# One block for all eight phases, a new buffer order in the long cross attention, and latent rows ahead of the scores

### What does this kernel compute?

```python
x = x + _L0_xattn_ref(_layernorm(x), ctx_1024, ctx_1024, ...)   # causal cross attention: 64 queries, so 64 keys
x = x + _L0_attn_ref(_layernorm(x), ...)                        # gated state space layer
x = x + _L0_ffn_ref(_layernorm(x), ...)                         # attention over batches, then 8 experts, top 2
x = x + _L1_xattn_ref(_layernorm(x), ctx_1024, ctx_1024, ...)   # long cross attention: all 1601 keys
x = x + _L1_attn_ref(_layernorm(x), ...)                        # rotary attention with ALiBi slopes
x = x + _L1_ffn_ref(_layernorm(x), ...)                         # latent attention, then 4 experts, top 1

def _L1_xattn_ref(q, k, v, Wq, bq, Wk, bk, Wv, bv, Wo, bo):
    qh = _split_heads(q @ Wq.T + bq)
    kh = _split_heads(k @ Wk.T + bk)
    vh = _split_heads(v @ Wv.T + bv)
    scores = jnp.einsum('bhqd,bhkd->bhqk', qh, kh) * scale
    attn = jax.nn.softmax(scores, axis=-1)
    out = jnp.einsum('bhqk,bhkd->bhqd', attn, vh)
    out = out.transpose(0, 2, 1, 3).reshape(B, S, D_MODEL)
    return out @ Wo.T + bo

def mla_attention(x, Wq, Wdkv, Wuk, Wuv, Wo, ln_g, ln_b):       # in _L1_ffn_ref
    q = (x @ Wq.T)...
    latent = layernorm(x @ Wdkv.T, ln_g, ln_b)                  # 64 columns
    k = (latent @ Wuk.T)...
    v = (latent @ Wuv.T)...
    q = apply_rope(q)
    k = apply_rope(k)
    ...
```

### What does the change do?

- All eight phases are in one block; both barriers go. Semaphores of phases that are done are cleared by GpSimd inside a later phase.
- The long cross attention puts all buffers on the left side, those that are needed first at the beginning, so that they don't lie on the buffers of the experts before it; its weights, the context of batches 0 and 1 and the four key and value chunks of batch 0 wait for nothing of the phase before. The row loads wait for the last stores. The ones rows of `k_block` are filled by one small memset and two DMAs in place of two memsets of 8 x 6404; the first spread of the queries (`q_bd_r[0]`) is on VectorE in place of GpSimd; the addition of the output bias to the rows moves behind the fill of batch 1.
- attn1's loads and GpSimd's constants wait only until the last batch has begun (`space_free`), its rows until those of the first eight batches are stored.
- Latent attention: the mean is taken out of the projection's weights once (`w_lat0`), so that the projected rows have mean zero; the scaling of the latent rows goes from VectorE to ScalarE; in the order of a half round "latent" stands ahead of "scores", and "norm_latent" and "turn_latent" stand around "turn_att", ahead of the first max subtraction.

The diff, without changes of indentation, cut to its core:

```diff
@@ end of the file: build
-    sems = []
     with nc.Block() as block:
-        done = attention_phase(nc, block, sems, "left", None, dr, "xattn0", ...)
...
-        moe_phase(nc, block, sems, "right", done, dr, "ffn0m", ...)
-    end_phase(nc, sems)
-    cross_attention_phase(nc, dr, "xattn1", x_in=x3, out=x4)
-    sems = []
-    with nc.Block() as block:
-        done = attention_phase(nc, block, sems, "left", None, dr, "attn1", ...)
+        a0 = attention_phase(nc, block, None, "left", None, dr, "xattn0", ...)
+        m0 = state_space_phase(nc, block, None, "right", a0, dr, "ssm0", ...)
+        f0 = attention_phase(nc, block, None, "left", m0, dr, "ffn0a", ...)
+        e0 = moe_phase(nc, block, a0.sems + m0.sems, "right", f0, dr, "ffn0m", ...)
+        x = cross_attention_phase(nc, block, f0.sems + e0.sems, "left", e0, dr, "xattn1", x_in=x3, out=x4)
+        a1 = attention_phase(nc, block, None, "left", x, dr, "attn1", ...)
+        f1 = attention_phase(nc, block, x.sems, "right", a1, dr, "ffn1a", ...)
+        e1 = moe_phase(nc, block, None, "left", f1, dr, "ffn1m", ...)
@@ def attention_phase
             yield "bias", front, f
+            yield "latent", back, b + 1
             yield "scores", front, f
-            yield "latent", back, b + 1
             yield "stats", front, f + 1
+            yield "norm_latent", back, b + 1
             yield "turn_att", back, b
-            yield "norm_latent", back, b + 1
+            yield "turn_latent", back, b + 1
             yield "shift0", front, f
             yield "out", back, b
             yield "shift1", front, f
-            yield "turn_latent", back, b + 1
@@ sync
             if before:
+                before.space_free(sp)
@@ scalar
+            def normalise_latent(i, g):
+                if latent:
+                    act.wait_ge(lat_rstd, i * GROUPS + g + 1)
+                    if i == 0 and g == 0:
+                        act.wait_ge(lat_zeroed, SLOTS)
+                    for s in slots_of(g):
+                        nc.scalar.activation(lat[s][:, 0:64], ps[s][:, 1, 3 * P:3 * P + 64], ACT.Identity,
+                                             scale=lat_r[g][:, s % GS:s % GS + 1]).then_inc(lat_ready, 1)
@@ vector
-            def normalise_latent(i, g):
...
-                        nc.vector.tensor_scalar(lat[s][:, 0:64], ps[s][:, 1, 3 * P:3 * P + 64], lat_mv[g][:, at, 0:1],
-                                                lat_r[g][:, at:at + 1], ALU.subtract, ALU.mult).then_inc(lat_ready, 1)
+            def center_weights(i, g):
+                if latent and i == 0 and g == 0:
+                    dve.wait_ge(weights_loaded, 16 * len(loads))
+                    nc.vector.tensor_reduce(lat_sum[:, 0:1], w_lat[:], AX.X, ALU.add).then_inc(w_lat_steps, 1)
...
+                    nc.vector.tensor_tensor(w_lat0[:], w_lat[:], lat_sum[:, 1:2].broadcast_to([P, 64]),
+                                            ALU.subtract).then_inc(w_lat_steps, 1)
@@ def cross_attention_phase
+        def psum_free(pe):
+            pe.wait_ge(out_ready, B)
+
+        def space_free(eng):
+
+            eng.wait_ge(second_in_psum, (B - 1) * NH + 1)
@@ sync
-                sp.dma_start(x_res[:, 0:TC], xv[0]).then_inc(x_loaded[0], 16)
+            for dst, src in first_loads:
+                sp.dma_start(dst[:], src).then_inc(kv_weights_loaded, 16)
+            sp.dma_start(c_t[0][:, 0:C_FIRST], ctx[:, 0, 0:C_FIRST]).then_inc(c_first_loaded, 16)
+            sp.dma_start(c_t[0][:, C_FIRST:KEYS], ctx[:, 0, C_FIRST:KEYS]).then_inc(c_loaded[0], 16)
                 for dst, src in loads:
                     sp.dma_start(dst[:], src).then_inc(q_weights_loaded, 16)
...
+            sp.dma_start(c_t[1][:], ctx[:, 1]).then_inc(c_loaded[1], 16)
+            before.finish_stores(sp)
+            for i in range(CH):
+                sp.dma_start(x_res[:, i * TC:(i + 1) * TC], xv[i]).then_inc(x_loaded[i], 16)
+            sp.wait_ge(zeroed, 4)
+            for par in range(2):
+                n = BLOCKS - 1 + par
+                sp.dma_start(k_block[par][MAX_ROW:KR, BLOCKS - n:BLOCKS].bitcast(F32),
+                             k_block[0][MAX_ROW:KR, 0:1].bitcast(F32).broadcast_to([PAIRS, n, KEYS])).then_inc(ones_loaded, 16)
@@ gpsimd
-                rstd_chunk(0)
-                rstd_chunk(1)
-                keys_low(0, 0)
-                keys_low(0, 1)
-                rstd_chunk(2)
-                rstd_chunk(3)
...
-                spread_first(0, 0)
-                keys_low(0, 2)
-                keys_low(0, 3)
-                pool.wait_ge(k_lo_ready, NC)
-                nc.gpsimd.memset(k_block[0][MAX_ROW:KR].bitcast(F32), 1.0).then_inc(zeroed, 1)
+            for c in range(NC):
+                keys_low(0, c)
+            for i in range(CH):
+                rstd_chunk(i)
@@ vector
                 normalise_rows(1)
+            dve.wait_ge(q_weights_loaded, 16 * len(loads))
+            dve.wait_ge(q_ready, 1)
+            nc.vector.tensor_tensor(q_bd_r[0][:].rearrange("p (h q) -> p h q", h=H), q_all[:, 0:S].unsqueeze(1).broadcast_to([P, H, S]),
+                                    head_mask[:].unsqueeze(2).broadcast_to([P, H, S]), ALU.mult).then_inc(q_first_spread, 1)
                 statistics(3)
@@ tensor
+            pe.wait_ge(kv_weights_loaded, 16 * len(first_loads))
+            pe.wait_ge(c_first_loaded, 16)
+            for c in range(NC):
+                keys_and_values(c)
+            before.psum_free(pe)
                 pe.wait_ge(q_weights_loaded, 16 * len(loads))
...
-                keys_and_values(0)
-                keys_and_values(1)
                 turn_rows(0)
-                keys_and_values(2)
-                pe.wait_ge(o_bias_ready, 1)
                 queries(0)
+            pe.wait_ge(o_bias_ready, 1)
                 for blk in range(BLOCKS):
                     query_copies(0, blk)
-                keys_and_values(3)
```

More of the change, by code:

```diff
@@ L103, in attention_phase @@
         w_lat = sb("w_lat", [P, 64]) if latent else None
+        w_lat0 = sb("w_lat0", [P, 64]) if latent else None
+        lat_sum = sb("lat_sum", [P, 2]) if latent else None
         wk_lat = sb("wk_lat", [P, WQK - 1, P]) if latent else None
@@ L167, in attention_phase @@
         kept = sem("kept")
+        w_lat_steps = sem("w_lat_steps", latent)
         lat_in_psum = sem("lat_in_psum", latent)
@@ L315, in _ @@
         def _(pool):
+            if before:
+                before.space_free(pool)
             e2 = 1e-6 if second_norm == "rms" else 1e-5
@@ L832, in rows_stored, with move_chunk @@
             sp.wait_ge(stored, n // TC * 16 * STORES + 1)
+        def move_chunk(sp, i, ahead):
+            if ahead:
+                sp.wait_ge(hn_ready, i * TC + TC)
+                sp.sem_inc(wait_carried, 1)
+                sp.dma_start(xa[:], xv[i + 1]).then_inc(x_loaded, 16)
+            for t in range(TC):
+                sp.wait_ge(y_used, i * TC + t + 3)
+                if by_position:
+                    for q in range(P // B):
+                        sp.dma_start(ov[i * TC + t, q], y[q * B:(q + 1) * B, t]).then_inc(stored, 16)
+                else:
+                    sp.dma_start(ov[i * TC + t], y[:, t]).then_inc(stored, 16)
+            if ahead:
+                sp.dma_start(base[:], bv[i + 1]).then_inc(base_loaded, 16)
         def finish_stores(sp):
+            move_chunk(sp, CH - 1, ahead=False)
             rows_stored(sp, TILES)
@@ L855, in _ @@
             before.finish_stores(sp)
[L857 to L876, removed]
+            with sp.Fori(0, CH - 1) as i:
+                move_chunk(sp, i, ahead=True)
         @block.gpsimd
@@ L1101, in _, with state_space_phase @@
             over_chunks(pe, step)
-        return Handoff(rows_stored, finish_stores, psum_free)
-def state_space_phase(nc, block, sems, side, before, dr, name, *, x_in, out):
+        return Handoff(rows_stored, finish_stores, psum_free, lambda eng: None, sems)
+def state_space_phase(nc, block, retired, side, before, dr, name, *, x_in, out):
     TC = 4
@@ L1550, in _, with cross_attention_phase @@
                 add_out(1, c)
-        return Handoff(rows_stored, finish_stores, psum_free)
-def cross_attention_phase(nc, dr, name, *, x_in, out):
+        return Handoff(rows_stored, finish_stores, psum_free, lambda eng: None, sems)
+def cross_attention_phase(nc, block, retired, side, before, dr, name, *, x_in, out):
     TC, CH = 4, 4
@@ L1609, in cross_attention_phase @@
         w_kv = sb("w_kv", [P, 2, P])
+        w_q = sb("w_q", [P, P])
+        w_q3 = sb("w_q3", [P, BLOCKS, MAX_ROW])
+        bq3 = sb("bq3", [MAX_ROW, BLOCKS])
+        c_t = [sb(f"c{n}", [P, KEYS]) for n in range(2)]
+        k_hi = sb("k_hi", [P, KEYS + 1], F32R)
+        k_lo = sb("k_lo", [P, KEYS], F32R)
+        k_full = sb("k_full", [P, 2, CK[-1][1]])
+        k_block0 = sb("k_block0", [KR, BLOCKS, KEYS], F32R)
+        q_copies = sb("q_copies", [MAX_ROW, BLOCKS, T])
+        q_all = sb("q_all", [P, T])
```

(117 more changed lines are left out.)

973 lines of the change are left out of this document (468 added, 505 removed).

### What does the profiler show before the change?

One profiled execution on the slowest core, in us unless ns is written; L12 is line 12 of the kernel. 1 busy time (PEld: TensorE's weight loads), 2 busy tenths in 40 slices (PEclk: granted clock), 3 DMA queues, 4 the chain that ended last, 5 costly groups with the idle time before them and its releaser, 6 DMA issues. The chain is left out here.

```text
span 1714.0 us, 47478 instructions
## 1 busy us (share of the span) xinstructions
PE 1575.5 (92%) x16995; PEld 1262.4 (74%) x17010; DVE 1137.1 (66%) x2712; ACT 964.9 (56%) x1878; POOL 609.2 (36%) x613
## 2 busy tenths in 40 slices
PE   7989688995799999999999999999997898888998
PEld 5656465764388888888888888888885676666676
DVE  5665574654667778778787777777873675776444
ACT  4544354341476777777777777677775233444432
POOL 3431563121742434425334344353340433432000
PEclk9989898997899999999999999999999898998999
DMA  1120112013345455454455554544542001002000
GB/s 46 33 72 1 47 36 89 22 28 90 77 101 128 114 126 130 122 135 116 123 128 126 126 126 122 131 120 122 131 102 53 22 20 46 23 23 90 25 20 17
DMA packets 101946, 137.47 MB, mean 80 GB/s; under 512 B 27480, under 2 KB 71769, under 8 KB 101342
## 3 DMA queue, kind: packets, MB, share of 16 engines
q1 hardware_dynamic: 99546, 134.95, 31.1%
q10 hardware_dynamic: 2308, 1.27, 0.3%
HBM read 46.97 MB, written 10.49 MB: 34 GB/s over the span
## 5 line engine op out<-in xcount | busy, mean ns | idle before, releaser
L2042 DVE TENSOR_REDUCE xattn_part_max<-xattn_ring 128x1 f32<-128x400 f32 (+1 forms) x1024 | 518.4, 568 | 182.5 <-PE xattn_ring L2163 174.0
L1953 ACT ACTIVATE xattn_expo<-xattn_ps_b 128x512 f32<-128x512 f32 (+1 forms) x832 | 442.8, 603 | 107.6 <-PE xattn_ps_b L2186 104.2
L2186 PE MATMUL xattn_ps_b<-xattn_q_block,xattn_k_block 104*128 104x256 f32 (+1 forms) x1664 | 343.5, 301 | 4.1 <-DMA xattn_k_block<-xattn_k_lo 1.7
L2163 PE MATMUL xattn_ring<-xattn_k_hi,xattn_q_bd_r 128*128 128x400 f32 (+1 forms) x1024 | 321.8, 375 | 9.2 <-DVE xattn_part_max L2042 8.2
L2186 PEld LDWEIGHTS xattn_ps_b<-xattn_q_block,xattn_k_block 104*128 104x128 f32 (+1 forms) x1664 | 279.7, 186 | 44.0 <-issue 20.2
L1860 POOL TENSOR_TENSOR xattn_k_lo<-xattn_k_full,xattn_k_hi 128x400 fp32r<-128x400 f32 (+1 forms) x128 | 133.5, 1043 | 478.5 <-ACT xattn_k_full L1925 472.6
L2201 PE MATMUL xattn_ps_o<-xattn_expo,xattn_v 128*32 128x128 f32 x6656 | 208.3, 274 | 0.0
L2163 PEld LDWEIGHTS xattn_ring<-xattn_k_hi,xattn_q_bd_r 128*128 128x128 f32 x1024 | 171.7, 190 | 31.1 <-issue 15.9
L2201 PEld LDWEIGHTS xattn_ps_o<-xattn_expo,xattn_v 128*32 128x32 f32 x6656 | 173.9, 110 | 26.4 <-issue 21.8
L2151 PE MATMUL xattn_ring<-xattn_w_kv,xattn_c 128*128 128x128 f32 (+1 forms) x832 | 116.0, 279 | 0.0
L2151 PEld LDWEIGHTS xattn_ring<-xattn_w_kv,xattn_c 128*128 128x128 f32 (+1 forms) x832 | 107.2, 191 | 11.7 <-issue 2.2
(11 more groups left out here) (432 smaller groups left out, 2588.5 us busy)
## 6 DMA issues: line engine op xcount, KB each, us to landing
xattn_k_block<-xattn_k_hi SPq DMA_DIRECT2D x256, 100.1 KB, 2.2
xattn_c<-ctxT SPq DMA_DIRECT2D x32, 800.5 KB, 4.3
xattn_k_block<-xattn_k_hi SPq DMA_DIRECT2D x256, 100.0 KB, 2.2
xattn_k_block<-xattn_k_lo SPq DMA_DIRECT2D x128, 100.1 KB, 2.2
xattn_k_block<-xattn_k_lo SPq DMA_DIRECT2D x128, 100.0 KB, 2.2
ffn0m_w<-moe_w SPq DMA_DIRECT2D x2, 1024.0 KB, 6.9
ffn1m_w<-moe_w SPq DMA_DIRECT2D x2, 1024.0 KB, 6.2
xattn_x<-x SPq DMA_DIRECT2D x16, 64.0 KB, 2.0
```

Of the source, the lines that this page charges most:

```text
L1953: nc.scalar.activation(expo[n % EXPOS][0:kn, half * 512:half * 512 + 512], ps_b[0:kn, h % SCORES], ACT.Exp).then_inc(exp_ready, 1)
L2042: nc.vector.tensor_reduce(part_max[:, j, c:c + 1], src[:, 0:CK[c][1]], AX.X, ALU.max).then_inc(first_max, 1)
L2163: nc.tensor.matmul(dst[:, 0:w], q_bd_r[par][:, j * Q:(j + 1) * Q], k_hi[:, a:a + w], start=True, stop=True).then_inc(first_in_psum, 1)
L2186: m = nc.tensor.matmul(ps_b[0:kn, h % SCORES, blk % 2 * BC:(blk % 2 + 1) * BC], k_block[par][:, blk, k0:k0 + kn], q_block[par][:, blk * BC ...
```

### How fast was the old version?

| | |
|---|---|
| Median of 3 runs | 1713.0 us (1711.42 to 1715.71) |
| Profiled execution | 1715.78 us, span 1714.0 us, mean granted clock 0.96 |
| PE busy | 1575.5 us (92%), 16995 instructions |
| DVE busy | 1137.1 us (66%) |
| ACT busy | 964.9 us (56%) |
| POOL busy | 609.2 us (36%) |
| DMA | 137.47 MB, mean 80 GB/s |

### What happened to the run time?

New time over old: 0.976, so faster.

| | before | after |
|---|---|---|
| Median | 1712.3 us (1711.42 to 1715.71, 4 runs) | 1671.9 us (1668.56 to 1674.96, 4 runs) |
| Ratio | | 0.976, 95% interval 0.9737 to 0.9784 |
| Profiled execution, span | 1714.0 us, granted clock 0.96 | 1669.6 us, granted clock 0.972 |
| PE / DVE / ACT / POOL busy | 1575.5 / 1137.1 / 964.9 / 609.2 us | 1563.5 / 1130.7 / 967.9 / 598.7 us |

What follows compares the result with a forecast made beforehand. The prediction took the hand-over between stages, not TensorE or VectorE, as the limit, with latent-stage waits besides. Gains of 17 (first hand-over with score pass) + 8 + 8 = 33 us gave 1713 - 33 = 1680 us, range 1668 to 1693.

Steps and rivals of the forecast that it cites:

- First hand-over: Experts into long cross attention: keys, values run in TensorE's idle time, first score pass at about 421.5, 14 us earlier.
- Score pass: Start of the long cross attention, 37.7 us: part of the stalls beside GpSimd's fills and VectorE's norm go, 3 us.
- Second hand-over: Long cross attention into attn1: weights and rows load under the last batch, about 5 us remain of 12.9, gain 8 us.
- Latent attention: Latent stage: TensorE's waits of 1.2 and 0.5 us hidden behind scores, six of eight halves gain about 1.4 us, 8 us.
- The rival, slower long batches: 32 long batches: new buffer places and merged queues add 1.2 us each, 38 us in all, giving 1718 us; slower 0.02.

### Why the kernel became 40 us faster, and where the forecast of 33 us was off

**The main cause.** The kernel went from 1712.3 to 1671.9 us because TensorE stands idle far less at three places, in the latent attention, at the hand-over into the long cross attention and at the one out of it, and somewhat less in the score pass behind the first of these hand-overs. Put back one at a time, they cost 14.8 us (the latent attention as it was, 1686.7 us), 10.6 us (no loads and no keys ahead of the experts' last stores, 1682.5 us) and 6.6 us (attn1's loads behind the last store, 1678.5 us). GpSimd's long fills in the preparation of the long cross attention, put back with its additions of the output bias, cost 7.1 us (1679.0 us). Together that is 39.1 us of the 40.4. That the sum comes out so close is in part luck: the trace puts only 3.7 of the last 7.1 us down to the stage in which the fills lie.

**First hand-over: right.** The forecast was that keys, values and loads of the long cross attention run under the experts' end and bring its first score pass 14 us forward, to 421.5 us. It began at 422.6; from the end of VectorE's last expert work it takes 12.5 us less (29.2 to 16.6 us; 17.1 to 17.4 us in the other traces). One reading behind the forecast was off: 411.28 is where the row loads were issued before the change, and their rows were used from 414.11 on. The gain rests on the run-ahead and not on the barrier, which the forecast named as what breaks the chain: with the single block kept, but loads and keys held back, this stretch took 27.9 us.

**Score pass: right cause, size too small.** The forecast was that 3 us of stalls go; the pass became 7.4 us shorter (37.7 to 30.3 us). VectorE's norm in this pass is held up while GpSimd works: a single norm instruction, 0.32 us at best, lasted 5.08 us before and at most 2.05 us after. The longest one before began at 437.3 us, beside a fill of ones of 5.43 us that had begun at 436.8, and ended when the fill did. With the two 5.4 us fills of ones back on GpSimd the norm of the last four tiles took 5.39 in place of 1.10 us, TensorE waited 6.8 in place of 3.1 us, and the pass took 33.9 us. The additions alone, moved back, did nothing (30.5 us in the one run of it). The fill costs in two ways: it holds the norm that it lies beside, and it pushes GpSimd's spreads of the queries and the additions behind it onto the last norm. The norm before that one was not freed: it took 5.8 us before and 4.9 us after, as the spreads now lie there. The Trainium skill, "SBUF — State Buffer", section "🔬 SBUF: two separate sides", says that one pair of ports is an exclusive lock between GpSimd and a VectorE instruction that is in a two-port mode or has two SBUF inputs (the latter only while GpSimd reads SBUF), and that whoever starts first has it for the whole instruction. By that rule the loser waits out the other's instruction, and the trace agrees as far as it goes: the long norm instructions stand only where GpSimd is busy, and the longest ends with the fill; which mode the norm ran in no run here shows. About 3.7 us of the 7.4 are shown that way. The other half goes with the granted clock of the pass, 0.86 before and 0.94 after: with the fills back the clock stayed at 0.94 and TensorE's busy time at 23.9 us, against 26.3 before. What raised that clock was not tested. It is not that keys and loads come earlier: with both held back the pass was still 30.3 us.

**Second hand-over: right.** The forecast was that loads under the last batch leave about 5 us from the last output addition to attn1's first projection, a gain of 8 us. The trace of the kernel after shows 8.7 us (12.9 to 4.2 us); the six other traces with this hand-over took 5.0 to 5.7 us, a gain of 7 to 8. With no barrier but late loads it was 13.1 us, so again the loads under the last batch are the cause; the barrier itself cost nothing that these runs show. The whole became 6.6 us longer in that run, which fits the 5.0 to 5.7 us better than the 4.2.

**Latent attention: the step that was mis-sized, 14.7 us in place of 8, and in part misread.** The forecast was that the new order hides TensorE's waits of 1.2 and 0.5 us for the latent rows and their copy in six of eight half rounds. Two things were missed.

First, the clock. The waits themselves were worth what was forecast: at full clock a half round took 14.7 to 14.8 us before and 13.4 us after (12.8 the last), over six of them 8.5 us. It is the 1.2 us wait that went; at the place of the 0.5 us wait TensorE still stands 0.5 us in most half rounds, so that here the right number has some luck in it. But with the waits some half rounds ran at a granted clock of 0.89, part of the time at the lower of the two levels (1.2 against 2.4 GHz), and took 16.3 to 16.5 us, 1.6 to 1.8 us more. In the kernel before three of the six were such, with the latent part put back four were again, after the change none. Three times 1.7 is 5.0 us, and 1.1 us more were gained at the start of the stage. In the traces the dips go with the waits: none of the six half rounds is long in the five traces without the 1.2 us wait, three or four are in the traces of the kernel before, of the old latent attention and of the new order alone; which wait tips which half round they do not show.

Second, the order was taken to hide the waits by itself. It does not. The whole kernel, with the latent rows scaled on either engine in either order:

| | scaling on VectorE | scaling on ScalarE |
|---|---|---|
| old order | 1686.7 us | 1700.5 us |
| new order | 1686.4 us | 1671.9 us |

With the new order alone VectorE has GpSimd's deviations at 1478.8 but first takes the row maxima (2.36 us) and scales at 1481.23, so TensorE waits 2.09 us in place of the old 1.2 and 0.5. With the scaling on ScalarE in the old order, ScalarE waits 1.95 us for the deviations with the exponentials behind it, and the copy that TensorE needs stands behind these: up to 2.04 us of waiting in place of 0.5, with the 1.2 us kept, and half rounds of 17.5 to 18.7 us. Only both together fit: ScalarE is free while VectorE takes the maxima, and the scaling stands ahead of the exponentials. The Trainium skill, "PSUM — Partial Sum Buffer", section "Engine vs sequencer instructions", calls the queues of ScalarE, VectorE and GpSimd strict first in, first out. By that rule a step is as early as everything ahead of it in its queue, and the trace agrees: 2.36 us of maxima and 1.94 us of exponentials are what stood ahead. With the mean taken out of the weights, ScalarE does the scaling in one instruction with one factor for each row; no run tests another way to do it there.

**The rival, slower long batches: did not happen.** The forecast's strongest way to the other side was 1.2 us more for each of the 32 long batches, from new buffer places and merged queues. They took 844.8 us in place of 847.5, and 842 to 845 us in the seven experiments. The 2.7 us go with two stretches of 26.4 us among the first four batches at a granted clock of 0.94 before and 1.00 after; no run tests this, and it is of the size by which profiles of like stages differ here, as are the 0.4 us that attn1 and the 1.8 us that ffn1m (the last experts) took longer.

### What carries over to other kernels?

At a phase boundary count what the next phase needs that does not depend on the last one (weights, other inputs, products of them); if it has buffers and PSUM of its own it can run ahead, and that was worth 10 to 11 us at one boundary here and 7 to 9 us at the other, while the barriers themselves were worth 0 to 1 us. When a stage waits in each half round, look at every engine's own order before moving a step: moving the scaling to ScalarE cost 14 us in the old order and gained 15 us in the new one, and the new order gave nothing with the scaling on VectorE, depending on what stood ahead in the queue. And price a recurring wait at more than its length: here removing the waits gave 8.5 us by itself and 5.0 us more by TensorE's clock.

### What did the runs show of the hardware?

- TensorE's granted clock is 1.00 through six half rounds of 12.8 to 13.4 us in which it does not wait for the latent rows, and 0.89 in stretches that hold three or four of them when each has waits of 1.2 and 0.5 us. Such short waits were not expected to touch it.
- A VectorE instruction of 0.32 us can last 5.08 us beside GpSimd work, here until a fill of 5.43 us had ended. What costs is where the long GpSimd instructions come to lie: additions of 4.9 us cost nothing at one place and, pushed by a 5.4 us fill, held the norm for 5.39 us at another.
- Taking the barriers away without running ahead gained 1.2 us at one hand-over (29.2 to 27.9 us) and nothing (12.9 to 13.1 us) at the other.
